# Six experts' weights split earlier under the attention of a two-layer gated cross-attention and mixture kernel, with two instructions reordered

**Profile.** One profiled execution on the slowest core, in us unless ns is written; L12 is line 12 of the kernel. 1 busy time (PEld: TensorE's weight loads), 2 busy tenths in 40 slices (PEclk: granted clock), 3 DMA queues, 4 the chain that ended last, 5 costly groups with the idle time before them and its releaser, 6 DMA issues.

```text
span 1344.9 us, 35180 instructions
## 1 busy us (share of the span) xinstructions
PE 1236.4 (92%) x8236; PEld 1124.8 (84%) x8237; DVE 1041.2 (77%) x3925; ACT 850.4 (63%) x3115; POOL 644.4 (48%) x970
## 2 busy tenths in 40 slices
PE   8989999999858999999999899999998479999997
PEld 6979999999756899999898788888887469999996
DVE  4668999999996666666665799999999856666664
ACT  3558888888753666666654777777788434444442
POOL 2313666666662444444461245555557724444444
PEclk9899999999879999999999999999999789999998
DMA  7001222225443444444440121222254324444443
GB/s 197 19 12 45 81 79 68 76 80 175 146 161 94 73 75 78 73 76 74 68 96 1 32 64 61 81 65 76 76 163 142 123 57 79 80 73 79 78 72 52
DMA packets 98214, 110.95 MB, mean 82 GB/s; under 512 B 11825, under 2 KB 88881, under 8 KB 98097
## 3 DMA queue, kind: packets, MB, share of 16 engines
q1 hardware_dynamic: 71504, 73.68, 18.5%
q0 software_dynamic: 26592, 35.93, 15.6%
HBM read 62.05 MB, written 47.51 MB: 81 GB/s over the span
## 4 chain that ended last, share of the span: by engine, by line
PE 50%; DVE 29%; ACT 8%; issue 8%; DMA 2%; SPq 1%; POOLq 1%; POOL 1%; DVEq 0%; PEldq 0%; PEld 0%; ACTq 0%
PE SC L533 8%; PE SC L534 8%; PE SC L535 8%; ACT EX L867 7%; DVE PTl L1047 6%; PE PT L762 5%; DVE nmx L1057 3%; DVE EX L1105 3%; PE MB L535 2%; PE MB L533 2%; PE MB L534 2%; PE SC L636 2%; DVE bst L1114 2%; PE XB L755 1%; DVE xTl L1180 1%
## 5 line engine op out<-in xcount | busy, mean ns | idle before, releaser
L867 ACT ACTIVATE EX<-SC,nmx 128x77 f32<-128x77 f32 x1024 | 318.9, 345 | 51.7 <-DVE nmx L1057 51.5
L867 ACT ACTIVATION_READ_ACCUMULATOR EX<-SC,nmx 128x1 f32 x1024 | 232.6, 227 | 0.0
L533 PE MATMUL YB<-VW,PTh 128*128 128x264 f32 x640 | 191.6, 299 | 1.6 <-DVE PTl L1047 1.6
L534 PE MATMUL YB<-VW,PTh 128*128 128x264 f32 x640 | 185.1, 289 | 0.0
L535 PE MATMUL YB<-VW,PTl 128*128 128x264 f32 x640 | 184.6, 288 | 0.0
L1553 POOL DMA_INDIRECT out<-yt,spot x71 | 110.1, 1550 | 151.3 <-DMA out<-yt,spot 83.5
L1553 POOL DMA_INDIRECT x_between<-yt,spot x71 | 109.7, 1544 | 151.7 <-DMA x_between<-yt,spot 107.7
L1508 POOL DMA_INDIRECT expert_rows_in<-xn,slot x128 | 136.6, 1067 | 63.5 <-issue 44.6
L533 PE MATMUL SC<-A,xTh 128*128 128x462 f32 (+1 forms) x384 | 143.3, 373 | 2.4 <-DVE xTl L1180 2.1
L855 ACT ACTIVATE PTh<-PT 128x512 fp32r<-128x512 f32 (+1 forms) x192 | 104.1, 548 | 64.0 <-PE PT L654 63.7
L535 PE MATMUL SC<-A,xTl 128*128 128x462 f32 (+1 forms) x384 | 137.5, 358 | 0.0
(11 more groups left out here) (307 smaller groups left out, 3621.8 us busy)
## 6 DMA issues: line engine op xcount, KB each, us to landing
xgt<-expert_rows_in SPq DMA_DIRECT2D x142, 132.0 KB
Wraw<-in_up SPq DMA_DIRECT2D x16, 512.0 KB, 4.8
Wraw<-in_dn SPq DMA_DIRECT2D x16, 512.0 KB, 6.1
xin<-in_x SPq DMA_DIRECT2D x32, 128.0 KB
xr<-in_x SPq DMA_DIRECT2D x32, 128.0 KB, 2.2
x_between<-x SPq DMA_DIRECT2D x32, 128.0 KB, 2.5
xin<-x_between SPq DMA_DIRECT2D x32, 128.0 KB
xr<-x_between SPq DMA_DIRECT2D x32, 128.0 KB, 2.4
```

The costliest lines, as they stand in the source:

```text
L533: mm(ps, hi_w, hi_m, start=first, stop=False)
L534: mm(ps, hi_w, lo_m, start=False, stop=False)
L867: m = f(EX[:, q, h * NKEY:(h + 1) * NKEY], SC[g][:, k:k + NKEY], ACT.Exp, bias=nmx[:, q, h:h + 1], accum_out=esum[:, q, h:h + 1])
```

**Timings so far.**

| what | value |
|---|---|
| median of three runs | 1343.86 us (1341.78 to 1345.7) |
| the profiled execution's own time | 1346.63 us |
| its span in the trace | 1344.9 us |
| busy: TensorE, VectorE, ScalarE, GpSimd | 92%, 77%, 63%, 48% |
| ScalarE's copy of one expert's weights (x16) | 1.936 us |
| VectorE's subtraction of 1408 columns (x16) | 1.613 us |
| GpSimd's subtraction of 640 columns (x16) | 1.560 us |

**Reference program.**

```python
x = x + tanh(g_xattn[0]) * cross_attention(layernorm(x), ctx)   # 16 heads of 64, softmax over 77 keys
x = x + tanh(g_ffn[0]) * moe0(layernorm(x))   # 8 experts, top 2 of sigmoid scores + bias; relu squared, hidden 512
x = x + tanh(g_xattn[1]) * cross_attention(layernorm(x), ctx)
x = x + tanh(g_ffn[1]) * moe1(layernorm(x))   # 8 experts, top 2, softmax of the two logits; gelu, hidden 512
```

**Modification.** The load, the copy and the subtraction of experts 0, 1, 5, 6, 2 and 7 come earlier: the first load in step 20 and not 26. Experts 3 and 4 stay at the end. The load of expert 0 waits for the attention products of 16 tiles and not of 24, and that of expert 2 for 24. TensorE turns the second group of probabilities before the next tile's rows and not after them. VectorE takes the reciprocal of the softmax sums after the routing's product and not ahead of the second layer norm's statistics.

```diff
-LOAD_AT = {26: (0,), 27: (1,), 28: (2,), 29: (5,), 30: (6,), 31: (7,), 32: (3, 4)}
-HI_AT = {27: (0,), 28: (1,), 29: (2,), 30: (5,), 31: (6,), 32: (7, 3), 33: (4,)}
+LOAD_AT = {20: (0,), 21: (1,), 22: (5,), 23: (6,), 27: (2,), 28: (7,), 32: (3, 4)}
+HI_AT = {22: (0,), 23: (1,), 24: (5,), 25: (6,), 28: (2,), 29: (7,), 32: (3,), 33: (4,)}
 HI_ORDER = [e for es in HI_AT.values() for e in es]
-LO_AT = {28: (0,), 29: (1,), 30: (2,), 31: (5,), 32: (6, 7), 33: (3,), 35: (4,)}
+LO_AT = {23: (0,), 24: (1,), 25: (5,), 26: (6,), 29: (2,), 30: (7,), 33: (3,), 35: (4,)}
...
                         for e in LOAD_AT.get(s.c, ()):
-                            if e == 0:
-                                sp.wait_ge(pv_d, T0 + NT * (B - 1) // B)
+                            if e in (0, 2):
+                                sp.wait_ge(pv_d, T0 + (16 if e == 0 else 24))
...
                     turn_probs(0)
+                    turn_probs(1)
                     t = s.at(1)
                     if t.exists(NT):
                         pe.wait_ge(xn1_d, t.done(T0))
                         for c in range(KC):
                             m = turn(XB[:, c * P:(c + 1) * P], xn1[:, t.slot(2), c * P:(c + 1) * P], ident[:])
                         m.then_inc(t1, 1)
-                    turn_probs(1)
                     scores(1)
...
-                    if r.exists(NT):
-                        dve.wait_ge(ex_d, r.done(T0 * 3, 3))
-                        wait(dve, nrm_d, r.at(-2).done(T0 * 3, 3))
-                        v.reciprocal(rinv[:, r.slot(2), :], esum[:, r.slot(2), :]).then_inc(rc_d, 1)
                     if in_y:
                         dve.wait_ge(yc_d, t.done(T0))
                         v.bn_stats(bst[:, 1, t.slot(2), :], x1[:, t.slot(2), :]).then_inc(st2, 1)
...
                         v.tensor_tensor(ohr[:, qb], oh[:, qb], MB[:, E:2 * E].unsqueeze(1).broadcast_to(both),
                                         ALU.mult).then_inc(rb_d, 1)
+                    if r.exists(NT):
+                        dve.wait_ge(ex_d, r.done(T0 * 3, 3))
+                        wait(dve, nrm_d, r.at(-2).done(T0 * 3, 3))
+                        v.reciprocal(rinv[:, r.slot(2), :], esum[:, r.slot(2), :]).then_inc(rc_d, 1)
                     probs_low(0)
```

**Estimate beforehand.** The prediction took VectorE's work to set the pace of layer 0's attention steps. Its terms, 2 x 0.5 + 2 x 0.5 - 3.6 - 1 - 1, gave -3.6 us; it kept -2.5 us, predicting 1341.3 us, range 1333 to 1349 us.

**Effect.** Faster: a run takes 1.2% less time than it did.

The kernel after takes 1327.28 us (median of four runs, 1323.76 to 1328.29) against 1342.82 us for the kernel before on the same chip. The ratio is 0.9877, with a 95% interval from 0.9851 to 0.9903. That is faster by 15.5 us. The forecast was 1341.3 us and the range began at 1333 us, so the result lies outside it. The profiled execution has a span of 1326.1 us.

What follows compares the result with a forecast made beforehand.

Steps and rivals of the forecast that it cites:

- what the reciprocal's place is worth: VectorE's reciprocal costs the same wherever it stands, unless a wait for the copied probabilities hides it: about -1 us in all.
- VectorE at 9 taken as VectorE's pace: Slices 5 to 11 show VectorE at 9, so layer 0's attention steps run at its pace; an undisturbed step takes 8.70 us.
- The turns of TensorE: Turning the second probabilities first removes TensorE's wait for the stretched normalisation in split steps: 0.3 us in 12 steps, -3.6 us.
- The moved splits: Six experts' splits move from steps 28 to 32 into equally full steps 23 to 30: balance about zero, +0.5 us per layer.
- ScalarE's copies: ScalarE's 1.94 us copies fall in steps without a split once more per layer: about +0.5 us in each.
- The price of a split: A step with one expert's split takes 11.99 us, 3.29 us more than an undisturbed step of 8.70 us.
- The emptied step 32: The step that held two splits took 12.34 us, has no scores, and should fall to about 7 us.
- the prediction's way to a slower kernel: Low-clock TensorE keeps the emptied step near 10 us, moved splits cost 3.3 us each: about +3 us per layer, 1350 us.
- The clock of TensorE: Separated split steps should leave TensorE slow for less time: an estimated -1 us.

**Why the prediction was wrong.**

**What decided the time.** The main cause of the gain is the new place of the reciprocal. With the reciprocal moved alone the kernel took 1325.59 us, ratio 0.9875 (0.9850 to 0.9900), and the whole change took 1327.28 us, ratio 0.9877. In its old place, third in VectorE's step, the reciprocal waited for the last exponential of the tile before, and all of VectorE's later work waited behind it. In layer 1 this closed a loop through two engines: the maxima of one group on VectorE, ten exponentials on ScalarE, the reciprocal, and VectorE's work up to the next maxima. The loop took 9.43 us, where VectorE's own work needed 8.95 us, and the reciprocal's wait was 0.44 us of the difference in nearly every step. The trace of before put 16.8 us of VectorE's idle time down to this one pair, 14.0 us of it in layer 1. Moved the other way, to the head of the step, the reciprocal took the kernel to 1369.32 us and those waits to 44.2 us.

**The step that failed: what the reciprocal's place is worth.** The prediction said that the reciprocal costs the same wherever it stands, unless a wait for the copied probabilities hides it, and gave it 1 us. It measured 17.5 us. The instruction's own time, 0.25 us, is indeed the same in both places, but the term looked only at a wait behind its new place. It did not ask what the instruction waits for in its old one. In this kernel the instruction delayed by its wait, not by its length.

**The step ahead of it: VectorE at 9 taken as VectorE's pace.** The prediction read the slices of layer 0 and wrote that its attention steps run at VectorE's pace. That was right: VectorE was busy 79.65 of the 80 us from 240 to 320 us, and the reciprocal waited for nothing there. The 0.11 us that a step of layer 0 still gained came from two VectorE instructions that ran shorter behind the moved reciprocal (0.68 to 0.63 us and 0.77 to 0.71 us), for a reason that no run shows. In layer 1, with the same structure, VectorE was busy 75.48 of the 80 us from 920 to 1000 us and had a wait of 0.44 us in most steps. A slice shows 9 for both. The sum was built on layer 0 and carried to layer 1 unchecked, and 12.1 of the 14.2 us that the reciprocal alone saved between steps 3 and 34 of the two layers were in layer 1 (299.98 to 287.88 us, against 283.46 to 281.36 us in layer 0).

**The turns of TensorE: -3.6 us expected, nothing measured.** The prediction held that turning the second group of probabilities first takes a wait of TensorE out of the split steps. With the turns reordered alone the kernel took 1342.68 us, ratio 1.0001 (0.9984 to 1.0018). ScalarE's wait of 0.87 us for the turns vanished, and 0.80 us came back as longer waits for VectorE's maxima. TensorE and ScalarE arrived early at a point that VectorE set. The split steps gained 0.4 us in both layers together.

**The moved splits: about nothing, as reasoned, but with wrong sizes inside.** The prediction held that the change moves the splits of six experts' weights from one full stretch of VectorE into another and that the balance is near zero, +2 us in all with ScalarE's copies. With the weights' new steps alone the kernel took 1343.03 us, ratio 0.9995 (0.9970 to 1.0019). The price of a split was read from one step of 11.99 us, 3.29 us more than a plain one; the four steps with one split took 11.36 us on average in layer 0 and 11.22 us in layer 1, 2.65 and 1.79 us more. The emptied step 32 was to fall from 12.34 to about 7 us; alone it fell to 8.90 and 9.54 us, because TensorE's products of the values then ended it (2.01 us of waiting in layer 0, after 3.5 us at a granted clock of 0.51). That TensorE at its low clock would hold this step was the prediction's way to a slower kernel. With all parts of the change together step 32 took 6.99 and 7.43 us, but in layer 0 step 33 then took 9.72 us against 7.69 us, so that the two steps together came to 16.71 us, against 16.59 us with the new steps alone (16.19 and 16.73 us in layer 1). Most of what step 32 gained there, step 33 lost. The moved splits cost about as much as at their old place, a little more in layer 0. Two split steps of layer 1 before took 11.25 and 11.23 us, two after 11.28 and 11.26 us, but the last of four splits in a row reaches into step 27, which took 9.92 and 9.74 us against 8.56 and 8.94 us with the reciprocal moved alone: GpSimd's part of the split runs at its start, beside VectorE's normalising, which took 1.47 us there in layer 0 and 0.39 us in a step without a split.

**The clock of TensorE: -1 us expected, too small to tell.** The prediction expected TensorE to be slow for less time once the split steps are apart. With the weights' new steps alone the mean granted clock of ten runs lay between 0.965 and 0.974 of full speed, against 0.963 to 0.970 in nineteen runs of the kernel before, and the time was 1343.03 us. Its interval, 0.9970 to 1.0019, neither shows nor excludes a gain of 1 us.

**What stays open.** The spans of the two profiled executions, before and with the reciprocal moved alone, differ by 1344.9 - 1324.6 = 20.3 us, of which 14.2 us lie between steps 3 and 34. The rest lies ahead of step 3 of layer 0 (3.1 us) and between the two layers' stretches (4.4 us), and the last mixture took back 1.4 us. The first two of these stretches hold the first attention steps of a layer as well as unchanged work, and they also vary between kernels with the same order of VectorE (the stretch between the layers took 371.73 us before, and 369.43 us with TensorE's turns reordered), so they were not taken apart. Open too is why two instructions of VectorE ran shorter behind the moved reciprocal in layer 0.

**What to carry to other kernels.**

In a software pipeline whose engines run in fixed order, ask of every instruction that reads another engine's late result how far behind its producer it stands, and try it later, as far as its own reader allows: here an instruction of 0.25 us was worth 17.5 us. Before calling an engine the bottleneck, compare the period of a step with the sum of its work in each stretch, and look in the list of its waits for one that comes back once in every step. Two layers with the same code can have different limits, so read both.

**What the runs showed of the hardware that was not expected.**

In the steady steps of layer 1, before the change, the small comparison `oh` (128 x 16 elements, median 0.175 us over the kernel) took 0.66 us in most steps, inside the loop of VectorE and ScalarE. GpSimd worked on a sum of 128 x 256 at that time. VectorE's row and GpSimd's row in the kernel before:

```profile
891.23 0.66 DVE L1184 TENSOR_TENSOR oh<-iota,xn 128x16 f32<-128x16 f32 x1
```

```profile
891.13 0.74 POOL L1485 TENSOR_TENSOR xr<-xr,tgbo 128x256 f32<-128x256 f32 x1
```

The two end together, at 891.89 and 891.87 us. In the kernel after, VectorE's instruction beside that sum was `sent`, with a median of 0.72 us in layer 1 from 805 to 945 us against 0.15 us before, and the sum itself took 1.35 us against 0.74 us. So about 0.5 us of a step of layer 1 is such a stretch, in both kernels, and it moves from one instruction to the next rather than vanishing. The Trainium skill, in "GPSIMD Engine Reference", section "Specifications", says that GpSimd's SBUF interfaces are shared with VectorE, with contention for VectorE's instructions in a 2-port mode or with two SBUF inputs. Both stretched instructions have two SBUF inputs, which agrees.
